# State-space mixer with a gated FFN on eight cores: own product accumulated onto the previous part, both decayed grams of a group together, one GpSimd wait per pair of steps

## What was changed

A unit's own product no longer has a PSUM bank of its own: VectorE scales the previous part in its bank and adds D * x there, TensorE accumulates the own product onto it (start=False) in the next step, between the two projections, and VectorE multiplies the bank by the gate's silu, which ScalarE now writes to `y` in SBUF. The bank that comes free takes the transposes of the previous tokens. The two products of decay and gram of a group stand together at the end of VectorE's odd step, and GpSimd waits for them once per pair of steps (`decayed`). Half of a group's exponents are made by VectorE (all of group 1's). From group 1 on, the B half of the bc item is split into high and low parts as the other items are. The ffn items start one step later, the up projection's scale is applied when the hidden rows are turned, the first own product moves to step 2, and head and tail are reordered; the last unit takes other banks and tiles.

```diff
...
 FFN_ITEMS = 16
-FFN_FROM = 1
+FFN_FROM = 2
...
 def is_split(n):
 
+    return ITEMS[n] != ("bc", 0, 0)
...
+                def decayed(u):
+
+                    pool.wait_ge(m_done, u + 1)
...
                         for n in ahead[0:2]:
                             low(n)
+                        decayed(s)
                         y_rstd(c // 2)
-                        for n in ahead[2:5]:
+                        ffn_loads(s)
+                        for n in ahead[2:7]:
                             low(n)
-                        ffn_loads(s)
-                        for n in ahead[5:7]:
-                            low(n)
-
...
                         return
                     act.wait_ge(*loaded(n))
-                    if PLACE[n] >= NSPLIT:
-                        act.wait_ge(*used(SPLIT[PLACE[n] - NSPLIT]))
-                    cs = slice(0, width(n))
-                    act.activation(whi[PLACE[n] % NSPLIT][:, cs], raw(n), ACT.Copy).then_inc(hi_act, 1)
+                    if not in_ring(n):
+                        act.wait_ge(bc_mm, ITEMS[n][1])
+                    elif PLACE[n] >= NSPLIT:
+                        act.wait_ge(*used(RING[PLACE[n] - NSPLIT]))
+                    cs = slice(0, split_width(n))
+                    act.activation(hi_of(n)[:, cs], raw(n)[:, cs], ACT.Copy).then_inc(hi_act, 1)
 
...
                 def gate(u):
 
                     act.wait_ge(g_mm, 2 * (u + 1))
-                    act.activation(pg[:, :], pg[:, :], ACT.Silu).then_inc(gate_silu, 1)
+                    after(act, yt_mm, u - 1)
+                    act.activation(y[u % 2][:, :], gate_bank(u)[:, :], ACT.Silu).then_inc(gate_silu, 1)
...
                 def exponents(g):
 
                     act.wait_ge(cum_in[g % 2], 16 * ((g + 1) // 2))
-                    for h in range(HPG):
+                    for h in range(HPU):
                         at = g * HPG + h
                         last = act.activation(lm[g % 2][:, h, :], lm[g % 2][:, h, :], ACT.Relu,
                                               bias=cum[:, at:at + 1], scale=-1.0)
...
-                def decays(g):
-                    act.wait_ge(under, 2 + g)
-                    act.activation(lm[g % 2][:, :, :], lm[g % 2][:, :, :], ACT.Exp, scale=-1.0).then_inc(decay, 1)
-
-                def first_decays(half):
-
-                    if half:
-                        act.wait_ge(under_dve, 2)
+                def decays(g, half):
+
+                    if exponents_by_vector(g, half):
+                        act.wait_ge(under_dve, 2 + g)
                     else:
-                        act.wait_ge(under, 2)
-                    part = lm[0][:, half * HPU:(half + 1) * HPU, :]
...
+                def exponents(g):
+
+                    dve.wait_ge(cum_in[g % 2], 16 * ((g + 1) // 2))
+                    for h in range(0 if exponents_by_vector(g, 0) else HPU, HPG):
+                        at = g * HPG + h
+                        last = dve.tensor_scalar(lm[g % 2][:, h, :], lm[g % 2][:, h, :], cum[:, at:at + 1], 0.0,
+                                                 ALU.subtract, ALU.min)
+                    last.then_inc(under_dve, 1)
+
...
                 def scale_prev(u):
 
                     dve.wait_ge(yp_mm, u + 1)
-                    dve.tensor_tensor(by_head(pyp[:, :]), by_head(pyp[:, :]), heads(ecum, u), ALU.mult).then_inc(y_scaled, 1)
-
-                def add_own(u):
-
+                    dve.tensor_tensor(by_head(y_bank(u)[:, :]), by_head(y_bank(u)[:, :]), heads(ecum, u),
+                                      ALU.mult).then_inc(y_scaled, 1)
+
+                def add_skip(u):
+
+                    dve.wait_ge(y_scaled, u + 1)
+                    dve.wait_ge(dx_done, u + 1)
+                    dve.tensor_tensor(y_bank(u)[:, :], y_bank(u)[:, :], dx[:, :], ALU.add).then_inc(y_skip, 1)
+
+                def gated(u):
                     dve.wait_ge(yo_mm, u + 1)
-                    dve.wait_ge(dx_done, u + 1)
-                    after(dve, yt_mm, u - 1)
-                    after(dve, sq_done, u - 1)
-                    dve.tensor_tensor(y[u % 2][:, :], pyo[:, :], dx[:, :], ALU.add).then_inc(y_sum, 1)
-
-                def add_prev(u):
-
-                    dst = y[u % 2][:, :]
-                    dve.wait_ge(y_scaled, u + 1)
-                    dve.wait_ge(y_sum, u + 1)
-                    dve.tensor_tensor(dst, pyp[:, :], dst, ALU.add).then_inc(y_whole, 1)
-
-                def gated(u):
-                    dst = y[u % 2][:, :]
-                    dve.wait_ge(y_whole, u + 1)
                     dve.wait_ge(gate_silu, u + 1)
-                    dve.tensor_tensor(dst, pg[:, :], dst, ALU.mult).then_inc(y_done, 1)
+                    dve.tensor_tensor(y[u % 2][:, :], y_bank(u)[:, :], y[u % 2][:, :], ALU.mult).then_inc(y_done, 1)
...
-                for s in range(2, UNITS - 1):
+                conv(BLOCKS)
+                gated(0)
+                conv(block_of(2, 0))
+                y_low(0)
+                x_dt_prev(1)
+                x_dt_own(1)
+                skip(1)
+                exponents(1)
+                decayed_gram(1)
+                for s in range(3, UNITS):
                     a, b, c = s, s - 1, s - 2
                     if s % 2 == 0:
                         scale_prev(c)
-                        add_own(c)
-                        add_prev(c)
+                        add_skip(c)
+                        exponents(a // 2)
+                        conv(BLOCKS * (a // 2))
                         gated(c)
-                        decayed_gram(b)
+                        conv(block_of(a, 0))
                         y_low(c)
-                        conv(BLOCKS * (a // 2))
+                        conv(block_of(a, 1))
                         x_dt_prev(b)
-                        conv(block_of(a, 0))
                         x_dt_own(b)
-                        conv(block_of(a, 1))
                         skip(b)
-                        ffn(s - FFN_FROM)
                     else:
                         scale_prev(c)
-                        add_own(c)
-                        add_prev(c)
+                        add_skip(c)
+                        if s == 3:
+                            conv(block_of(2, 1))
+                        ffn(s - 1 - FFN_FROM)
                         gated(c)
                         conv(block_of(a, 0))
                         grams(b // 2)
                         y_low(c)
+                        conv(block_of(a, 1))
                         y_variance(c // 2)
                         x_dt_prev(b)
+                        x_dt_own(b)
+                        skip(b)
+                        ffn(s - FFN_FROM)
                         decayed_gram(b)
-                        ffn(s - FFN_FROM)
-                        x_dt_own(b)
-                        conv(block_of(a, 1))
-                        skip(b)
-                        add_group(c // 2)
+                        decayed_gram(s)
+                        if s < UNITS - 1:
+                            add_group(c // 2)
...
+                    if g > 0:
+                        wait_hi(pe, at)
+                        wait_lo(pe, at)
                     for t in range(2):
                         n = CHALO if t else T
                         for k in range(KH):
                             ks = slice((t * KH + k) * P, (t * KH + k + 1) * P)
-                            last = pe.matmul(pbc[:, t * T:t * T + n], raw(at)[:, ks], xf[:, k, T - n:T],
-                                             start=k == 0, stop=k == KH - 1)
+                            if g > 0 and t == 0:
+                                lo = lo_ring[at % NRING]
+                                for m, (w, a) in enumerate(((bhi, xh), (bhi, xl), (lo, xh))):
+                                    pe.matmul(pbc[:, 0:T], w[:, ks], a[:, k, :], start=k == 0 and m == 0,
+                                              stop=k == KH - 1 and m == 2)
+                            else:
+                                last = pe.matmul(pbc[:, t * T:t * T + n], raw(at)[:, ks], xf[:, k, T - n:T],
+                                                 start=k == 0, stop=k == KH - 1)
                     last.then_inc(bc_mm, 1)
 
...
                 def x_transposes(u, tokens):
-                    if u == UNITS - 1:
-                        pe.wait_ge(x_silu, 2 * u + 2)
-                    elif tokens is prev:
-                        pe.wait_ge(x_silu, 2 * u + 2)
-                        after(pe, yl_done, u)
+                    pe.wait_ge(x_silu, 2 * u + 2)
+                    if tokens is prev:
+                        after(pe, xsp_done, u)
+                        if u == 0:
+                            pe.wait_ge(under, 2)
+                    else:
+                        after(pe, dx_done, u)
+                        after(pe, yl_done, min(u, UNITS - 2))
                         if u == 0:
```

(141 more changed lines are left out.)

331 lines of the change are left out of this document (158 added, 173 removed).

## The program it belongs to

```python
xn = _layernorm(x)                                     # x: 4 x 256 x 512
zxbcdt = xn @ in_proj_w.T                              # gate 8192, x 8192, B and C 8 x 128 each, dt 128
xBC = silu(causal_conv4(xBC) + conv_b)
dt = softplus(dt + dt_bias); xs = x * dt; Adt = -exp(A_log) * dt
# for every head, chunked in the reference:
y[i] = sum over j <= i of (C_i . B_j) * exp(cum_i - cum_j) * xs[j]  +  D * x[i]
y = y * silu(gate)
y = y * rsqrt(mean(y * y over a group of 1024) + 1e-5) * norm_w
s = y @ out_proj_w.T                                   # 8192 -> 512
hidden = silu(xn @ gate_w.T) * (xn @ up_w.T)           # 1792, ternary weights with row scales
out = x + s * silu(hidden @ down_w.T)
```

## Where the time went without the edit

| | |
|---|---|
| time, median of 2 runs | 320.03 us (319.83 to 320.23) |
| the profiled execution: its time, its span on the slowest core | 319.28 us, 317.7 us |
| spans of the eight cores | 314.3 to 317.7 us |
| busy in the span: TensorE, its weight loads | 298.6, 260.2 us |
| busy: VectorE, ScalarE, GpSimd | 252.5, 261.7, 244.1 us |
| DMA | 76.89 MB, mean 242 GB/s |

### One profiled run, no edit

One profiled execution on the slowest core, in us unless ns is written; L12 is line 12 of the kernel. 1 busy time (PEld: TensorE's weight loads), 2 busy tenths in 40 slices (PEclk: granted clock), 3 DMA queues, 4 the chain that ended last, 5 costly groups with the idle time before them and its releaser, 6 DMA issues.

```text
span 317.7 us, 7676 instructions; the slowest of 8 cores (314.3 to 317.7 us)
## 1 busy us (share of the span) xinstructions
PE 298.6 (94%) x2256; PEld 260.2 (82%) x2256; DVE 252.5 (79%) x528; ACT 261.7 (82%) x490; POOL 244.1 (77%) x131
## 2 busy tenths in 40 slices
PE   5798899999999999999999999998999989997994
PEld 5698788897988879897898879897897969896683
DVE  3579697979969798788969795777969785779985
ACT  2377669999989799879979799888979899899361
POOL 3565348995999489993999569992999759997750
PEclk9599999999999999999999999999999999999999
DMA  7999989999997799979987996849954897400001
GB/s 160 309 355 350 237 291 318 279 333 331 313 338 256 194 345 262 360 187 350 341 279 260 273 337 234 282 137 287 329 183 134 260 321 268 143 7 0 3 0 35
DMA packets 20200, 76.89 MB, mean 242 GB/s; under 512 B 2240, under 2 KB 3904, under 8 KB 18880
## 3 DMA queue, kind: packets, MB, share of 16 engines
q1 hardware_dynamic: 18288, 65.32, 64.5%
q0 software_dynamic: 1728, 11.01, 10.9%
q10 hardware_dynamic: 144, 0.07, 0.1%
HBM read 76.06 MB, written 0.33 MB: 240 GB/s over the span
## 4 chain that ended last, share of the span: by engine, by line
PE 68%; ACT 16%; issue 7%; DVE 6%; DMA 1%; ACTq 1%; POOL 0%; DVEq 0%; POOLq 0%
PE p_x L1120 23%; PE p_o L1152 10%; PE p_bc L1103 6%; PE p_g L1138 6%; ACT w_hi L496 4%; PE p_y_own L1233 4%; PE p_y_prev L1222 3%; PE p_t L1191 3%; PE p_bc L1251 3%; ACT L517 2%; ACT y_hi L525 2%; PE p_t L1198 2%; ACT x_conv L517 2%; DVE x_conv L763 2%; ACT x_conv L508 1%
## 5 line engine op out<-in xcount | busy, mean ns | idle before, releaser
L394 POOL TENSOR_TENSOR w_lo<-w_raw,w_hi 128x1024 fp32r<-128x1024 f32 (+1 forms) x95 | 228.6, 2430 | 57.6 <-ACT w_hi L496 57.1
L496 ACT ACTIVATE w_hi<-w_raw 128x1024 fp32r<-128x1024 f32 (+1 forms) x95 | 96.1, 1050 | 3.5 <-DMA w_raw<-in_dt_w 3.5
L763 DVE SCALAR_TENSOR_TENSOR x_conv<-p_x,param_cols,x_conv 128x255 f32<-128x255 f32 (+2 forms) x192 | 77.6, 472 | 6.5 <-ACT x_conv L508 6.3
L1120 PE MATMUL p_x<-xn_hi,w_hi 128*128 128x256 f32 x256 | 73.9, 289 | 0.9 <-DVE x_conv L763 0.9
L1120 PE MATMUL p_x<-xn_hi,w_lo 128*128 128x256 f32 x256 | 72.4, 283 | 0.0
L1120 PE MATMUL p_x<-xn_lo,w_hi 128*128 128x256 f32 x256 | 72.4, 283 | 0.0
L1120 PEld LDWEIGHTS p_x<-xn_hi,w_hi 128*128 128x128 f32 x256 | 48.9, 191 | 1.8 <-issue 1.1
L1120 PEld LDWEIGHTS p_x<-xn_lo,w_hi 128*128 128x128 f32 x256 | 49.0, 191 | 0.3
L1120 PEld LDWEIGHTS p_x<-xn_hi,w_lo 128*128 128x128 f32 x256 | 48.9, 191 | 0.0
L508 ACT ACTIVATE x_conv<-p_x,param_cols 128x256 f32<-128x256 f32 x64 | 32.5, 563 | 11.5 <-PE p_x L1120 9.9
L547 ACT ACTIVATE decay<-decay,dt_by_token 128x128 f32<-128x128 f32 x112 | 33.5, 391 | 0.0
(11 more groups left out here) (170 smaller groups left out, 573.5 us busy)
## 6 DMA issues: line engine op xcount, KB each, us to landing
w_raw<-in_w_items SPq DMA_DIRECT2D x104, 512.0 KB, 11.0
decay<-cum_rows_dram SPq DMA_DIRECT2D x7, 1024.0 KB, 8.3
ffn_w<-in_gate_t POOLq DMA_DIRECT2D x4, 896.0 KB, 10.4
ffn_w<-in_up_t POOLq DMA_DIRECT2D x4, 896.0 KB, 10.4
ffn_w<-in_down_t POOLq DMA_DIRECT2D x3, 1024.0 KB, 8.4
ffn_scale<-in_gate_s SPq DMA_DIRECT2D x4, 224.0 KB, 14.5
ffn_scale<-in_up_s SPq DMA_DIRECT2D x4, 224.0 KB, 6.6
x_tok<-in_x SPq DMA_DIRECT2D x2, 256.0 KB, 3.4
```

Of the source, the lines that this page charges most:

```text
L394: pool.tensor_tensor(lo_ring[n % NRING][:, cs], raw(n), whi[PLACE[n] % NSPLIT][:, cs].bitcast(F32), ALU.subtract).then_inc(lo_pool, 1)
L496: act.activation(whi[PLACE[n] % NSPLIT][:, cs], raw(n), ACT.Copy).then_inc(hi_act, 1)
L763: dve.scalar_tensor_tensor(dst[:, s:], src[:, 0:n - s], cw[:, col, TAPS - 1 - s:TAPS - s], dst[:, s:], ALU.mult, ALU.add).then_inc(taps, 1)
L1120: last = pe.matmul(bank[:, t * T:(t + 1) * T], w[:, ks], a[:, k, :], start=k == 0 and m == 0, stop=k == KH - 1 and m == 2)
```

## Forecast, written ahead of the run

TensorE was taken to bound the middle. 320.0 - 2.9 (B projections) - 3.5 (middle gaps) - 3.0 (ends) = 310.6, say 311 us, range 305 to 318.

## Measured

The kernel now needs 28.3% more time.

The changed kernel takes 410.9 us (median of 11 runs, 409.5 to 417.8) where the kernel before takes 319.8 us (10 runs): a ratio of 1.283, 95% interval 1.279 to 1.288. It is 91 us slower, where 9 us faster were forecast. Some executions show a lower granted clock on one half of the cores and a longer time, and the profiled one (412.2 us) is slightly such a one: cores 0 to 3 took 408.9 us in the median at a clock of 0.868, cores 4 to 7 403.7 us at 0.895, and on core 5 the longest exponent is 14.72 us, as on the core shown.

The account below looks back on a forecast made before the run.

Parts of the forecast that it names:

- cheaper B projections: B half of seven bc projections on TensorE: twelve split matmuls replace four float32 ones, 0.42 us saved each, 2.9 us in all.
- TensorE's gaps closed in the middle: Middle pairs of steps: half of TensorE's 1.03 us gap closed, 0.5 us in each of seven pairs, 3.5 us.
- the two ends: Head and tail of the kernel: reordering closes 1 us and 2 us of TensorE's gaps there, 3.0 us together.
- half the exponents come back to it: Middle pairs: VectorE takes over half the exponents; stated beside its savings, with no size given.
- VectorE's relief: VectorE loses one 0.69 us addition per unit, and its decayed grams take about 1.7 us less per pair.
- GpSimd's wait for the decayed grams: Middle pairs: with GpSimd stopped, a group's two decayed grams (1.22 us median, 2.06 mean) take about 1.7 us less.
- GpSimd has 6.3 us to spare in a pair: Middle pairs: GpSimd's spare 6.3 us was to cover its wait and the B residual.
- The tail: End of the kernel: the new order closes 2 us of TensorE's gap there.
- The head: Start of the kernel: the new order closes 1 us of TensorE's gap there.
- The rival named: VectorE's longer order before the gated product delays TensorE 1.5 us a pair, tail gains nothing: about 325 us; no separate chance.

## Afterwards

### Why the prediction was wrong

The forecast was 311 us, 9 us faster, by 2.9 us of cheaper B projections, 3.5 us of TensorE's gaps closed in the middle and 3 us at the two ends. Measured were 410.9 us against 319.8.

**The main cause.** VectorE's share of the decay exponents (tensor_scalar, SBUF to SBUF) is shut out for as long as GpSimd goes on from one weight residual to the next. In the changed kernel GpSimd does seven residuals in 16.28 us without a gap, right after its one wait per pair; VectorE reaches the exponents 1.7 us into them, and one instruction of 0.27 us lasts up to 14.7 us. In four of the six middle pairs one exponent stands through the whole run; in the other two VectorE gets in with one exponent at the end of each residual, and six exponents of 2.4 us each come to nearly the same. The gated product stands behind them in VectorE's order, so TensorE's y transposes wait 76.1 us in the six pairs, up to 13.8 us in one. The six pairs take 301.1 us in place of 217.9 (median of the eight cores of one execution each, from VectorE's product x_dt_prev, x times dt of the previous tokens, of unit 2 to that of unit 14): 83 of the 91 us. Some 6.5 us more lie in the tail. With the same VectorE instructions moved to where GpSimd waits anyway, the kernel took 323.6 us: 87 us of the loss were this one meeting. The instructions alone, put on the kernel before (with ScalarE's exp of them in two halves), made it 398.4 us from 321.2.

**The step that failed: "half the exponents come back to it" had no price.** The sum booked VectorE's relief and let the exponents stand as a remark. Even 8 x 0.27 = 2.2 us per pair would have eaten the 1.4 + 1.7 us of relief for the most part. The real price was hinted at by the kernel before, in the row that the prediction itself quoted: a decayed gram of 1.22 us at the median and 3.75 us at the longest. I took that for slower work when both engines run, and counted what the change would save. It was waiting: a gram that began at 229.30 us took 3.22 us, and ended 1.1 us after GpSimd's run of residuals, 224.37 to 231.39 us. Its own time is 1.2 us, so it was let in as that run ended. Read so, the question would have been which VectorE instructions with SBUF operands stand beside GpSimd's longest run after the change.

By the Trainium skill, SBUF — State Buffer, section "Who interferes with whom", VectorE's second pair of ports is shared with GpSimd under an exclusive lock: tensor_scalar from SBUF to SBUF can take the pair when its operands meet the conditions of that mode, an instruction with two SBUF inputs takes its read side, and the later of the two engines is blocked fully until the earlier one's instruction is done. The traces agree that the block is total, and on both forms of instruction. On its length they agree in the last two of the six pairs, where each exponent waited for one residual of 2.4 us. They differ in the first four, where one exponent stood for up to 14.7 us, through seven residuals.

**GpSimd's wait for the decayed grams: the mechanism was right, its side effect not seen.** All sixteen decayed grams took 1.21 to 1.22 us, as forecast. But the wait delays the run of residuals and so sets it against the next VectorE work. With the wait taken out the kernel still took 407.2 us: in the pair looked at the exponents were quick, and a decayed gram was blocked for 17.9 us in their place.

**"GpSimd has 6.3 us to spare in a pair" was wrong.** With the block removed it was busy 31.27 us and waited 5.55 us in a pair of 36.86 us. The wait and the B residual of 1.31 us took more than the 6.3 us. The six middle pairs, in which 0.4 us each were to be gained by the B projections and 0.5 us by the gaps, took 217.3 us in that kernel against 217.9 before: 0.1 us each. The first three take 36.9 us each, the last three 35.2 to 35.7. That they are bound by GpSimd is read from this sum and was not tried by itself.

**The B projection was sized right.** In the chain of waits twelve split products and the C half take 1.43 + 0.90 = 2.33 us against 2.82 us: 0.49 us saved, 0.42 forecast. The saving on TensorE did not come out in the length of the pairs.

**The tail was mis-sized.** 2 us were to be gained there. In fact each of the 48 last products had two waits of its own for the weight item's parts, and twelve took 2.7 to 3.0 us in place of 1.4 to 1.7. With those waits taken once per half the time fell from 323.6 to 317.4 us, and the tail, from unit 14's x_dt_prev product to the end, from 30.5 to 23.8 us, where it takes 25.3 us in the kernel before: 1.5 of the 2 us. The head, forecast 1 us shorter, went from 72.9 to 72.7 us.

**The rival named** was VectorE's order (both grams, group addition, scaled part, skip, exponents ahead of the gated product) delaying TensorE by 1.5 us a pair, 325 us. It pointed at the right place, but for a wrong reason: with that order kept and only the exponents taken out of it, the kernel took 326.5 us. That this is close to the rival's 325 us is chance, as 5 us of it are the tail's waits. The waits of up to 13.8 us in the changed kernel came from another engine.

**The clock added to it.** After each standstill TensorE's granted clock was 0.50 (1.2 GHz), and in the pair shown the gate's twelve products took 4.17 us in place of 2.75. Over the whole kernel TensorE was busy 322.1 us in place of 298.6. No run separates this part from the standstill.

Free of the block and of the extra waits, the new structure takes 317.4 us, 0.977 to 0.996 of the time before: a gain of 1 to 7 us, where 9 were forecast.

### What to carry to other kernels

Before work is moved to VectorE, look at what GpSimd does at the moment when it will run: an SBUF-to-SBUF instruction of 0.27 us can cost the whole rest of GpSimd's uninterrupted run, here up to 14.7 us. Several such instructions can also lose one of GpSimd's instructions each. A row whose longest time is several times its median is waiting for somebody; find out for whom before you count its mean as work, and place such instructions where GpSimd waits or has a gap. Keep semaphore waits out of an inner loop of short products.

### What the runs showed of the hardware

- The block of VectorE has two lengths. In the first four middle pairs of the changed kernel it ended with GpSimd's run of seven residuals, after 14.6 to 14.7 us; in the last two it ended with each residual, after 2.4 us, for one VectorE instruction at a time. With a wait of GpSimd after the first residual of its run, the longest exponent in the loop took 0.86 us.
- All blocks through more than one residual, in the traces of all these kernels, lie in a run of residuals with a DMA issue of GpSimd at its start: 14.7 us in the changed kernel (issue at 130.60 us, run from 131.21), 5.33 us in the kernel before with the exponents alone (issue at 144.79, run from 145.41), 17.9 us for a decayed gram in the kernel without GpSimd's wait. The exponent ahead of that issue at 144.79 waited 2.36 us, for one residual. In the last two pairs of the changed kernel no load is issued there. The issue is not enough by itself: in the first pair of the kernel without GpSimd's wait, four of the eight cores took turns behind it. What decides was not tried.
- Two semaphore waits ahead of each 256-column product nearly doubled its cost, from 0.14 us (1.65 / 12) to 0.25 us (3.04 / 12), at a granted clock of 1.00.
